# Eight PSUM banks, earlier offset products, single-block first codes and one-tile last parts in a quantised down product

## The diff under test

The down product uses all eight banks. The eight parts of two tiles become seven parts of two tiles and two of one tile (`PARTS`); the ninth part takes the first bank again. The offset products of parts 0 to 6 are issued before the maximum is known, as soon as their banks have been read, and five identity matmuls stand where 14 stood; parts 7 and 8 are opened inside the second and the fourth chunk. The first chunk's codes are made in five single blocks instead of pieces of one, two and two, and the pieces are dealt anew to the three engines (16 instead of 14). The residual sum of part 6 moves from DVE to POOL; DVE adds parts 4, 7 and 8. There are nine stores.

```diff
@@ -195,7 +195,7 @@
         xcode = xq_room.bitcast(u8).rearrange("p (t n b) -> p t n b", n=D, b=2)
         xqT = xnT[:, 1, :, :].bitcast(bf16)
 
-        y_sb = M_room[:, :].bitcast(fp32)[:, 0:TILES * D].rearrange("p (a t n) -> p a t n", t=2, n=D)
+        y_sb = M_room[:, :].bitcast(fp32)[:, 0:TILES * D].rearrange("p (t n) -> p t n", n=D)
         OT = FB + 1
         otmp = wf[:, :, :, :].rearrange("p f a n -> p (f a n)")\
             .rearrange("p (a t n) -> p a t n", a=OT, t=2)
@@ -295,7 +295,7 @@
         s_ot = sem("out_scaled")
         s_y = sem("y_ready")
         s_yd = sem("y_by_dve_ready")
-        s_store = [sem(f"y_stored{a}") for a in range(TILES // 2)]
+        s_store = [sem(f"y_stored{a}") for a in range(TILES // 2 + 1)]
 
 
         KJ = [(0, 3), (3, 6), (6, 8)]
@@ -338,7 +338,7 @@
             return bank(n)[:, 0:len(range(H)[hs]) * B * KEYS].rearrange("p (h b k) -> p b h k", b=B, k=KEYS)
 
 
-        PIECES = [[(0, 1), (1, 3), (3, 5)]] * 4
+        PIECES = [[(f, f + 1) for f in range(FB)]] + [[(0, 1), (1, 3), (3, 5)]] * 3
 
         def unit(n):
 
@@ -379,13 +379,24 @@
             return out
 
 
-        POOL_PIECES = [3, 10]
-        DVE_PIECES = [1, 5, 8, 12]
-        ACT_PIECES = [n for n in range(14) if n not in POOL_PIECES + DVE_PIECES]
-
-
-        POOL_SUMS = [0, 1, 2, 3, 5]
-        DVE_SUMS = [4, 6, 7]
+        POOL_PIECES = [3, 5, 12]
+        DVE_PIECES = [0, 1, 7, 10, 14]
+        ACT_PIECES = [n for n in range(16) if n not in POOL_PIECES + DVE_PIECES]
+
+
+
+        PARTS = [(2 * n, 2 * n + 2) for n in range(TILES // 2 - 1)] + [(TILES - 2, TILES - 1), (TILES - 1, TILES)]
+        POOL_SUMS = [0, 1, 2, 3, 5, 6]
+        DVE_SUMS = [4, 7, 8]
+        assert len(PARTS) == 9 and len(banks) == 8
+
+        def part_bank(n):
+            a, z = PARTS[n]
+            return banks[n % 8][:, 0:(z - a) * D]
+
+        def of_part(room, n):
+            a, z = PARTS[n]
+            return room[:, 0:z - a, :]
 
 
         X_DVE, X_ACT = [0, 1, 6], [2, 3, 7]
@@ -458,13 +469,13 @@
             preset(hq_room[1], 0, s_hzero)
 
             y_v = y_out.rearrange("b (t p) d -> p (b t) d", p=P)
-            for n in range(TILES // 2):
+            for n, (a, z) in enumerate(PARTS):
                 if n in POOL_SUMS:
                     sp.wait_ge(s_y, POOL_SUMS.index(n) + 1)
                 else:
                     sp.wait_ge(s_yd, DVE_SUMS.index(n) + 1)
-                sp.dma_start(y_v[:, 2 * n:2 * n + 2, :], y_sb[:, n, :, :]).then_inc(s_store[n], 16)
-            for n in range(TILES // 2):
+                sp.dma_start(y_v[:, a:z, :], y_sb[:, a:z, :]).then_inc(s_store[n], 16)
+            for n in range(len(PARTS)):
                 sp.wait_ge(s_store[n], 16)
 
 
@@ -591,8 +602,9 @@
 
 
             for n in POOL_SUMS:
+                a, z = PARTS[n]
                 pool.wait_ge(s_ot, n + 1)
-                pool.tensor_tensor(y_sb[:, n, :, :], otmp[:, n % OT, :, :], x_sb[:, 2 * n:2 * n + 2, :], ALU.add)\
+                pool.tensor_tensor(y_sb[:, a:z, :], of_part(otmp[:, n % OT, :, :], n), x_sb[:, a:z, :], ALU.add)\
                     .then_inc(s_y, 1)
 
 
@@ -1095,9 +1107,9 @@
                 dve.wait_ge(s_dn, n + 1)
                 if n >= OT:
                     dve.wait_ge(s_y, n - OT + 1)
-                dve.tensor_tensor(otmp[:, n % OT, :, :],
-                                  banks[n % 6][:, :].rearrange("p (t n) -> p t n", t=2),
-                                  out_row[:, :].unsqueeze(1).to_broadcast([P, 2, D]), ALU.mult).then_inc(s_ot, 1)
+                a, z = PARTS[n]
+                dve.tensor_tensor(of_part(otmp[:, n % OT, :, :], n), part_bank(n).rearrange("p (t n) -> p t n", n=D),
+                                  out_row[:, :].unsqueeze(1).to_broadcast([P, z - a, D]), ALU.mult).then_inc(s_ot, 1)
 
             def coded(n):
 
@@ -1105,21 +1117,23 @@
                 dve.tensor_scalar(code, src, sc[:, 20:21], ZERO_CODE, ALU.mult, ALU.add).then_inc(s_hqd, 1)
 
             def summed(n):
+                a, z = PARTS[n]
                 dve.wait_ge(s_ot, n + 1)
-                dve.tensor_tensor(y_sb[:, n, :, :], otmp[:, n % OT, :, :], x_sb[:, 2 * n:2 * n + 2, :], ALU.add)\
+                dve.tensor_tensor(y_sb[:, a:z, :], of_part(otmp[:, n % OT, :, :], n), x_sb[:, a:z, :], ALU.add)\
                     .then_inc(s_yd, 1)
 
+            coded(0)
             coded(1)
             dve.wait_ge(s_drow_sb, 1)
             dve.tensor_scalar(out_row[:, :], dscale_row[:, :], sc[:, 14:15], sc[:, 2:3], ALU.mult, ALU.mult)\
                 .then_inc(s_orow, 1)
-            coded(5)
-            coded(8)
+            coded(7)
+            coded(10)
             dve.wait_ge(s_orow, 1)
             scaled(0)
             scaled(1)
-            coded(12)
-            for n in range(2, TILES // 2):
+            coded(14)
+            for n in range(2, len(PARTS)):
                 scaled(n)
                 if n in DVE_SUMS:
                     summed(n)
@@ -1350,7 +1364,22 @@
                             k += 1
                     ins.then_inc(s, 1)
 
-            awake(14, 7)
+            def begun(n):
+
+                a, z = PARTS[n]
+                pe.matmul(part_bank(n), neg_code[:, :], wd_sum[:, :].unsqueeze(1).to_broadcast([P, z - a, D]),
+                          start=True, stop=False)
+
+            pe.wait_ge(s_wsum, FB)
+            begun(6)
+            pe.wait_ge(s_silu, UNITS)
+            for m in range(3):
+                begun(m)
+            pe.wait_ge(s_up, pooled(UNITS - 1))
+            pe.wait_ge(s_h, vectored(UNITS - 1))
+            for m in range(3, 6):
+                begun(m)
+            awake(5, 7)
             pe.wait_ge(s_colh, 1)
             pe.matmul(banks[7][:, 0:P], sc[:, 13:14].to_broadcast([P, P]), ident[:, :], start=True, stop=True)\
                 .then_inc(s_allh, 1)
@@ -1364,21 +1393,15 @@
                 else:
                     pe.wait_ge(s_hqp, POOL_PIECES.index(n) + 1)
 
-            def begun(m):
-
-                pe.matmul(banks[m % 6][:, :], neg_code[:, :], wd_sum[:, :].unsqueeze(1).to_broadcast([P, 2, D]),
-                          start=True, stop=False)
-
-            pe.wait_ge(s_wsum, FB)
-            for m in range(6):
-                begun(m)
             n = 0
             for cnk in range(4):
                 half, a = cnk // 2, cnk % 2
-                for q in range(2):
-                    if 2 * cnk + q >= 6:
-                        pe.wait_ge(s_ot, 2 * cnk + q - 5)
-                        begun(2 * cnk + q)
+                if cnk == 1:
+                    pe.wait_ge(s_hs, 1)
+                    begun(TILES // 2 - 1)
+                if cnk == 3:
+                    pe.wait_ge(s_ot, 1)
+                    begun(TILES // 2)
 
                 for qs, u in [([0, 1], 0), ([0, 1], 1)] if cnk < 1 else [([0], 0), ([0], 1), ([1], 0), ([1], 1)]:
                     for f in range(FB + 1):
@@ -1387,7 +1410,11 @@
                             n += 1
                         for q in qs:
                             tok = 256 * q + 128 * u
-                            out = banks[(2 * cnk + q) % 6][:, D * u:D * u + D]
+                            tile = 4 * cnk + 2 * q + u
+                            part = [lo <= tile < hi for lo, hi in PARTS].index(True)
+                            place = D * (tile - PARTS[part][0])
+                            done = tile == PARTS[part][1] - 1
+                            out = part_bank(part)[:, place:place + D]
                             if f < FB:
                                 pe.matmul(out, hq[half][:, a, f, tok:tok + P],
                                           wT[:, f, 2 * KD:3 * KD, :].rearrange("p i n -> p (i n)"),
@@ -1396,8 +1423,8 @@
                                 o = FR * a
                                 ins = pe.matmul(out, hq_rest[o:o + FR, half, tok:tok + P],
                                                 wT[o:o + FR, FB, 2 * KD:3 * KD, :].rearrange("p i n -> p (i n)"),
-                                                start=False, stop=u == 1)
-                                if u == 1:
+                                                start=False, stop=done)
+                                if done:
                                     ins.then_inc(s_dn, 1)
 
 
```

## The program it belongs to

```python
def _act_fake_quant(x, clip_factor):
    scale = jax.nn.sigmoid(clip_factor) * jnp.max(jnp.abs(x)) / QMAX
    return jnp.clip(_ste_round(x / scale), -QMAX - 1.0, QMAX) * scale
...
xq = _act_fake_quant(x, clip_x[0])
gate = jnp.einsum('bsh,ih->bsi', xq, _weight_fake_quant(w_gate))
up = jnp.einsum('bsh,ih->bsi', xq, _weight_fake_quant(w_up))
h = _act_fake_quant(jax.nn.silu(gate) * up, clip_down[0])
return jnp.einsum('bsi,hi->bsh', h, _weight_fake_quant(w_down))
...
x = x + jnp.tanh(g_xattn[0]) * _L0_xattn_ref(_layernorm(x, axis=-1), ctx_1024, ...)
x = x + jnp.tanh(g_ffn[0]) * _L0_ffn_ref(_layernorm(x, axis=-1), ...)
```

## The kernel as it stood

| what | value |
|---|---|
| median of 3 runs | 218.34 us (218.14 to 218.64) |
| the profiled execution | 218.8 us, span 217.0 us |
| mean granted TensorE clock | 0.973 of full speed |
| granted clock, 154 to 158 us by microsecond | 0.52, 0.50, 0.50, 0.78; 1.00 from 150 to 154 and from 158 to 161 |
| last block of h made by POOL | 195.29 us |
| largest of h on one partition (L1086) | 196.05 us |
| reciprocal of the scale (L1090) done | 197.53 us |
| last matmul (L1397) ends | 212.90 us |
| last residual addition (L1109, on 128x512) | 213.67 to 214.36 us |
| stores of y (L466) | 8 of 256 KB, 0.37 us each to issue, 2.1 to 2.4 us to landing |
| POOL's residual addition of 128x512 (L595) | 1.27 us |

### Profiler output for the unedited kernel

How to read it: one execution, slowest core, us unless ns; L and a number is a source line. 1 busy time by engine, 2 the same in 40 slices (tenths; PEclk the granted TensorE clock), 3 DMA queues, 4 the chain that set the end, 5 groups by cost and what they waited for, 6 DMA issues and landing times.

```text
span 217.0 us, 4483 instructions
## 1 busy us (share of the span) xinstructions
PE 193.8 (89%) x1355; PEld 134.1 (62%) x1358; DVE 169.5 (78%) x383; ACT 133.7 (62%) x274; POOL 141.3 (65%) x179
## 2 busy tenths in 40 slices
PE   4896996928999999999999999998769899998992
PEld 1895863817667777777677777666555554443551
DVE  0038779993899897998979799797877689888744
ACT  2169328785564559676676957769722798975800
POOL 4002466976799558887869878689570856793660
PEclk9999999995999999999999999999699999999998
DMA  5899940033330965898846486564994000000154
GB/s 130 310 383 350 308 149 5 0 62 60 63 60 0 214 136 139 203 217 154 198 89 125 87 157 121 101 116 92 130 218 146 0 0 5 0 0 3 48 193 145
DMA packets 60222, 26.68 MB, mean 123 GB/s; under 512 B 48273, under 2 KB 59185, under 8 KB 60209
## 3 DMA queue, kind: packets, MB, share of 16 engines
q1 hardware_dynamic: 59477, 26.51, 51.0%
q10 hardware_dynamic: 732, 0.01, 0.2%
HBM read 8.81 MB, written 2.10 MB: 50 GB/s over the span
## 4 chain that ended last, share of the span: by engine, by line
PE 49%; DVE 18%; ACT 13%; issue 9%; POOL 3%; ACTq 3%; DMA 2%; DVEq 0%; SPq 0%
PE bank L1206 11%; PE bank L1220 11%; DVE sm L862 6%; PE bank L1348 5%; PE bank L1143 5%; PE bank L1165 4%; PE bank L1392 4%; ACT area L611 3%; ACT area L647 3%; PE bank L1269 3%; DVE mx L843 2%; DVE M L932 2%; DVE Ssb L850 2%; ACT w_round L738 2%; ACTq L605 2%
## 5 line engine op out<-in xcount | busy, mean ns | idle before, releaser
L1220 PE MATMUL bank<-VW,PT 128*128 (+3 forms) x480 | 56.9, 277 | 4.2 <-DMA PT<-area 4.2
L1220 PEld LDWEIGHTS bank<-VW,PT 128*128 128x128 f16 (+1 forms) x480 | 47.3, 99 | 13.1 <-issue 4.6
L1206 PE MATMUL bank<-M,xnT 128*128 (+2 forms) x288 | 53.2, 339 | 2.0 <-DVE Ssb L850 2.0
L509 POOL TENSOR_TENSOR Ssb<-Ssb,rs 128x385 f32<-128x385 f32 (+1 forms) x47 | 40.1, 882 | 17.0 <-DVE rs L866 16.9
L517 POOL TENSOR_TENSOR area<-Ssb,area 128x385 f16<-128x385 f32 (+1 forms) x46 | 43.4, 973 | 6.8 <-ACT area L647 6.8
L1206 PEld LDWEIGHTS bank<-M,xnT 128*128 (+1 forms) x288 | 28.2, 98 | 23.1 <-DVE Ssb L850 2.2
L862 DVE TENSOR_REDUCE sm<-Ssb 128x5 f32<-128x385 f32 (+1 forms) x48 | 25.8, 572 | 7.7 <-ACT Ssb L661 7.3
L647 ACT ACTIVATE area<-Ssb 128x385 f16<-128x385 f32 (+1 forms) x48 | 24.0, 538 | 7.0 <-POOL Ssb L509 6.8
L843 DVE TENSOR_REDUCE mx<-bank 128x5 f32<-128x385 f32 (+1 forms) x48 | 26.7, 577 | 1.9 <-PE bank L1206 1.9
L850 DVE TENSOR_TENSOR Ssb<-bank,mx 128x385 f32<-128x385 f32 (+1 forms) x48 | 26.3, 575 | 0.0
L661 ACT ACTIVATE Ssb<-Ssb 128x385 f32<-128x385 f32 (+1 forms) x48 | 22.8, 536 | 2.3 <-DVE Ssb L850 2.3
(11 more groups left out here) (138 smaller groups left out, 290.0 us busy)
## 6 DMA issues: line engine op xcount, KB each, us to landing
area<-blank SPq DMA_DIRECT2D x5, 512.0 KB, 3.5
x_sb<-in_x_dram SPq DMA_DIRECT2D x4, 512.0 KB, 11.5
out_dram<-M SPq DMA_DIRECT2D x8, 256.0 KB, 2.1
Ssb<-blank SPq DMA_DIRECT2D x1, 1280.0 KB, 7.0
area<-in_L_xattn_w_q_dram SPq DMA_DIRECT2D x1, 1024.0 KB, 9.8
area<-in_L_xattn_w_kv_dram SPq DMA_DIRECT2D x1, 1024.0 KB, 13.7
area<-in_L_xattn_w_out_dram SPq DMA_DIRECT2D x1, 1024.0 KB, 13.6
wdf<-in_L_ffn_w_down_dram SPq DMA_DIRECT2D x1, 704.0 KB, 6.4
```

The source lines that it names most:

```text
L509: pool.tensor_tensor(v, v, wide(rs, par, c), ALU.mult).then_inc(s_norm, 1)
L1206: ins = pe.matmul(banks[base + c][:, 0:HB[c] * KEYS], xnT[:, a, kd, bass.ds(i * P, P)], rhs, start=k == 0, stop=k == 3 * KD - 1)
L1220: ins = pe.matmul(banks[6 + par][:, 0:D], PT[0:n, par, a, j, :], rhs, start=a + j + m == 0, stop=a == 1 and j == JB - 1)
```

## Measured

Run time went up by 1.3%.

| | before | after |
|---|---|---|
| median | 218.49 us (218.14 to 221.93, 4 executions) | 221.37 us (220.20 to 223.38, 4 executions) |
| ratio | 1 | 1.0127, 95% interval 1.0075 to 1.0178 |
| profiled execution | 218.8 us, span 217.0 us | 221.31 us, span 219.1 us |
| mean granted TensorE clock | 0.973 | 0.961 (the four: 0.961, 0.953, 0.960, 0.961) |

A forecast was written before the change was run, and what follows sets the result against it. PE was taken to bound the down product to the end, apart from a start waiting for codes and a tail on DVE and stores. 0.4 + 0.2 + 0.55 - 0.2, about 1 us gained, gave 217.3 us, range 216.5 to 218.3.

The forecast's parts named there:

- the strongest way to a slower time: Around the maximum: PE idles 0.6 and 1.3 us, clock halves for some 3.5 us, 219.2 us; held unlikely, slower given 0.13.
- The start: Start of the down product: single-block first codes let the remainder product start near 199.75 instead of 200.20 us, 0.4 us gained.
- The middle: Mid-stream offset products: one column block of 256 enters in each of two places, half of 0.43 us, 0.2 us gained.
- The tail: Last scaling and addition at 256 elements: 0.55 us gained; 0.2 us taken back for POOL's seventh sum and close stores.

## Afterwards

### Why the time came out 1.3% slower

The forecast was 217.3 us, about 1 us faster, from three gains: an earlier start by smaller first codes, fewer offset products in mid-stream, and a shorter tail of one tile. (An offset product takes the constant 128 of the 8-bit codes out again and opens a PSUM bank; an identity matmul is one whose result nobody reads, run to keep PE busy.) The measured time was 221.37 us against 218.49.

**The main cause is the granted clock.** The offset products were moved ahead of the maximum of `h`, and nothing was put in their old place. PE then idled for 0.41 us before the matmul that spreads the maximum (the front gap) and for 1.36 us between that matmul and the first product on codes (the rear gap), with 0.49 us of work between the two. As the down product began, the granted clock fell from 1.00 (2.4 GHz) to 0.50 (1.2 GHz), and in the profiled execution it stayed there from 198.6 to 205.4 us. Laid against an execution in which two more identity matmuls fill the front gap and the clock stays up, stage by stage from the reciprocal of the scale (the remainder product is the one on the last 64 features of a tile):

| stage, us | before | after | after, front gap filled |
|---|---|---|---|
| reciprocal to first remainder product | 2.67 | 3.24 | 2.40 |
| to the end of the last matmul | 12.70 | 14.58 | 12.50 |
| to the end of the last addition | 1.46 | 1.41 | 1.41 |
| to the end of the span | 2.64 | 2.31 | 2.36 |
| sum | 19.47 | 21.54 | 18.67 |
| time of that execution outside its span | 1.8 | 2.2 | 2.2 |

The last two columns differ by 2.87 us in the span, all of it in the first two rows, in which PE works at half clock for 6.8 us. The sum closes: 0.80 us gained in the span by the rest of the change, 2.87 lost to the clock, 0.4 lost outside the span, 2.5 us in all, which is 221.31 against 218.8 us of the two profiled executions.

**It is the idle time, by what undoes it.** An execution is counted as fallen here when its mean granted clock was 0.961 or less; most executions of the kernel before show 0.972 or 0.973. The changed kernel itself fell in 9 of 10 executions, in two series of runs. With the offset products put back behind the maximum and all else as in the change, the kernel took 218.08 us and none of four executions fell; the same kernel with its two last parts stored together fell in 2 of 10. With six offset products left early, and identity matmuls and the seventh offset product run behind the maximum, it took 218.38 us and fell in 1 of 4. With two more identity matmuls ahead of the maximum, which leave the 1.36 us but remove the 0.41 us, it fell in 5 of 16. The kernel before fell in 11 of the 53 that ran beside the experiments (one of 686 us is left out). So the two gaps together make the fall the usual case, and the rear gap alone cannot be told from the ordinary share of falls. The front gap alone was tried only at 0.15 us, where 4 of 12 fell, so what 0.41 us would do alone stays open. Whether a lone rear gap adds anything stays open too: in the one profile where the early offset products were the only edit, a gap of 1.77 us was followed by a fall at this place, but two executions of that kernel had a mean clock of 0.972 and 0.973.

A mean clock tells that the clock fell, not where. The place is known for the profiled executions alone: both of the changed kernel and the one with the early offset products alone lost the clock at the start of the down product, and the other eight, the kernel before among them, did not. In the changed kernel's second profile only 3.4 of the 6.8 us of extra time at half clock lay there. Where the executions that were counted as fallen without a profile lost theirs is not shown.

**The step of the prediction that failed** is the one that set the clock aside. It named this very course as the strongest way to a slower time, with gaps of about 0.6 and 1.3 us (measured 0.41 and 1.36), but called it unlikely, because an earlier gap of 1.81 us had left the clock up in the trace of the kernel before. That judged each gap by itself and by its length. Here two gaps, both shorter than 1.81 us, came close together, and the clock fell in 9 of 10 executions; with the front one filled it fell in 5 of 16. And the 1.81 us were one execution. Over the eleven profiles of this case that earlier gap was 1.71 to 1.85 us in nine, which kept the clock, and 1.86 and 1.89 us in two, the changed kernel's second profile and that of the early offset products alone, which fell to 0.50 behind it; whether the slightly longer wait tipped it there is not shown. One gap without a fall shows that the clock can hold, not that it will. The Trainium skill, page "TensorE: Matmul & The Clock Gate", section "Part 1: The HAM clock gate", says that what watches PE's activity runs freely and doesn't start anew with the kernel, so that the point at which the clock changes varies from run to run; the traces agree, with a fall 0.4 us after the first product on codes in one profile of the changed kernel and 1.65 us after it in the other. The price of that course was also too low: 219.2 us rested on the 3.5 us at half clock of an earlier stage, and behind the maximum it lasted 6.8 us in one profile and some 3.4 in another.

**The start** was put at 0.4 us and gave 0.27 (2.67 to 2.40 us; 2.40 too with the new codes alone in the kernel before). The forecast looked for the limit in ACT's second block and in the remainder's code on POOL. It was DVE's second block: its two single-block codes took 1.33 us together, the faster 0.49, PE waited 0.45 us for the second, and then ran without a wait to the remainder product. Why the second was slower is not shown; POOL was making codes at the time, but in the kernel before DVE made a piece of twice the size in 0.76 us beside POOL too.

**The middle** was put at 0.2 us and gave 0.20 (12.70 to 12.50).

**The tail** was put at 0.35 us and gave 0.33, but not where it was expected. Of the 0.55 us from halving the last scaling and addition only 0.05 arrived: DVE's addition of the first one-tile part (tile 14) took 0.99 us instead of 0.42 while POOL added the last two-tile part, and held up the last scaling. The rest, 0.28 us, came between the last addition and the end of the span, where the last store is 128 KB instead of 256: with the two last parts stored together, 256 KB again, that stretch was back at 2.62 us, against 2.64 in the kernel before. The Trainium skill, page "GPSIMD Engine Reference", section "2. Architecture", says that POOL's access port to SBUF is shared with DVE; the 0.99 against 0.42 us of the same addition agrees, and DVE's scaling, which reads one operand from PSUM, took 0.42 us beside the same POOL instruction.

**Outside the span** the changed kernel and its variants took 2.1 to 2.3 us, the kernel before 1.75 to 1.87, and this had no term in the forecast. Storing the last two parts together, eight stores as before, left it at 2.14 to 2.23 us, so it is not the ninth store. The new dealing of the codes alone gave 1.99 to 2.09, the early offset products alone 1.78 to 1.81. What it is stays open; it returns half of the 0.8 us gained. That is why the change seems worth only some 0.4 us even where the clock stays up: 218.06 us is the median of the eight executions with the front gap filled that had not fallen, against 218.44 us of the twelve of the kernel before at a mean clock of 0.972 or above on the same chip. For these two kernels the interval of the ratio, 0.9942 to 1.0008, still includes no change.

### What to carry to other kernels

Work that fills a wait of PE can also hold up its clock: before moving it off the wait, see what the wait will hold instead, and leave enough matmuls to fill it. Look at gaps that lie close together as one case, not each by its length. Judge a clock risk from several executions, by their mean clocks, since one gap that passed proves little. Before two sums are dealt to DVE and POOL for the tail, see whether they will run at the same time on SBUF operands.

### What the runs showed of the hardware that was not expected

The clock fell not in the longest gap but after it. In the changed kernel PE had resumed at 198.15 us, and the clock fell some 0.4 us later, in the short wait behind the first two products; in its second profile PE had resumed at 198.75 and the clock fell at 200.4, with PE busy; in the kernel with only the early offset products it fell more than a microsecond after PE had resumed at 202.18. One earlier gap, of 2.37 to 2.43 us, was followed by half clock in all eleven profiles. The same program shows mean clocks of 0.961 and 0.973 side by side, some 3.5 us of a time of 218, and the kernel before does so too, in 11 of 53 executions.
